# Padding by zero rows, last chunks routed singly, and expert weights read on ACT's queue

## The chip, the core and the metric

The kernel runs on one NeuronCore of a Trainium2 chip. The metric is the device time of one execution in microseconds (us). Its engines run their own instruction streams and meet at semaphores: PE (matmul), DVE (elementwise), ACT (activations), POOL (here indirect DMA) and SP (starts most DMAs).

## What is computed

A graph layer over N = 3327 nodes (padded to NP = 3328, 26 tiles of 128) with H = 128 features, and behind it a layer of E = 8 experts of which each node takes two:

```python
x = x + gnn(layernorm(x), adj)            # two GRU cells and three attention heads over a 3327 x 3327 adjacency
xn = layernorm(x) * gamma + beta
top_vals, top_idx = top_k(xn @ Wr + br, 2)
w = softmax(top_vals)
for e in range(8):
    y_e = gelu(xn @ W1[e] + b1[e]) @ W2[e] + b2[e]      # 128 -> 256 -> 128
    y = y + y_e * w_full[..., e, None]
x = x + y
```

## The kernel before

The first 723 us read the adjacency in pieces and make the attention and the sums over neighbours. The change touches what comes after.

**Chunks.** The nodes go through the GRU cells in seven chunks c = 0 to 6 (256 nodes, then 512 each). Of every chunk PE makes the edge products (`edge`), the attention sum (`attend`), turns the result of the chunk before (`turn_nodes`) and makes the node products (`node`). ACT makes the gates (`edge_gates` L817, L818, `node_gates` L832, L833) and the tanhs (L858, L862). DVE makes candidate (L1294, L1296) and `mix` (L1303 to L1305) for both cells, then the sum of the two (L1453).

**Routing.** SETS groups the chunks, (0,1), (2,3), (4,5), (6): `due(c, ago)` gives the set whose last chunk is `ago` back. `nodes_kept` (L1316, L1322) adds a chunk's result to x and takes its statistics; `deviations` (L1330 to L1347) makes a set's inverse deviations; ACT's `rows_normed` (L840) writes the normed rows of a set, twice each, for the scatter; PE's `raw_logits` (L1852) makes the router logits; DVE's `route` (L1365 to L1397) finds the two best experts; ACT's `weigh` (L849, L850) makes the two gate weights; PE's `ranks` and DVE's `place` (L1406 to L1411) give each row its slot in its expert's region of `sorted_dram`; POOL scatters the rows (L611), one instruction of 128 rows each, 52 in all. When all slots are known DVE makes the dispatch tables (L1465 to L1509): for each of 33 batches its expert, its first row, masks for rows past the expert's end, and its b1.

**Batches.** 33 batches of 256 rows. SP loads two numbers of the tables into registers (L542, L543), starts the read of the expert's W1 (L547) and of the rows (L548), a ring of NX = 6. DVE masks the rows and their ids four batches ahead (`batch_masked`, L1516, L1518). PE turns the rows (L1891), multiplies by W1 (L1901) and, three batches behind the turn, by W2 (L1914); ACT copies the turned rows (L874) and makes gelu (L883); DVE adds b2 (L1527), POOL scatters the results to `y_dram` (L617), two instructions a batch. All W2 and b2 lie in SBUF from the start.

**End.** SP reads both results of each node back in three pieces (PIECES), DVE adds each, times its gate weight, to x (L1543), and SP writes the output (L558).

The loops of the chunks set each engine's order; on ACT `rows_normed` and `weigh` stand behind the second tanh of a chunk, ahead of the next chunk's gates.

## Time and profile before

| | us |
|---|---|
| median of 3 runs | 1023.62 (1022.31 to 1024.62) |
| profiled execution | 1028.6 |
| its span | 1026.9 |
| busy in the span: PE, DVE, ACT, POOL | 875.1, 709.7, 609.8, 142.4 |

The span is shown in stages. In a row of a timeline the first number is the start in the span, the second the length; the bracket says how long the engine idled before, and what ended it. SP's register instructions are in no busy time.

### The profile page before, as it was taken

To read this page: it belongs to the slowest core of one execution; us is meant where nothing else is said; L and a number is where in the kernel's file an instruction comes from. 1 tells how busy PE (TensorE), PEld (TensorE's weight loads), DVE (VectorE), ACT (ScalarE), POOL (GpSimd) and SP (SyncE) were. 2 spreads that over 40 slices of the span, in tenths; PEclk is the share of its full clock that TensorE was granted. 3 is DMA by queue.
4 is the path that set the end of the run, shared out by engine and by line. 5 is a ranking of instruction groups with operands and counts; after the bars stand their busy time and mean duration, and the time that the engine had idled before them with its cause. 6 is when DMAs were issued, how large, how long until landed. Compare 5 with 4: busy or idle time off the path is not lost.

```text
span 1026.9 us, 10850 instructions
## 1 busy us (share of the span) xinstructions
PE 875.1 (85%) x2850; PEld 461.3 (45%) x2850; DVE 709.7 (69%) x1323; ACT 609.8 (59%) x883; POOL 142.4 (14%) x181
## 2 busy tenths in 40 slices
PE   5999999999699899999999999999999930476750
PEld 5634343466574344444444444444554520365640
DVE  6433333352799799999999999999478875223225
ACT  0655554521699788998989989989242421234320
POOL 0000000000010000010000010010004247255650
PEclk9999999999799999999999999999999965699975
DMA  9777767120189946545456475220600001344427
GB/s 277 269 266 266 247 233 255 63 85 16 23 218 331 318 146 167 123 115 137 115 144 188 114 167 120 82 102 1 198 1 24 20 29 52 90 123 118 117 73 202
DMA packets 118232, 144.70 MB, mean 141 GB/s; under 512 B 13600, under 2 KB 72642, under 8 KB 117282
## 3 DMA queue, kind: packets, MB, share of 16 engines
q1 hardware_dynamic: 114402, 136.29, 45.3%
q0 software_dynamic: 3776, 7.77, 2.2%
q8 instruction: 25, 0.41, 0.2%
q14 instruction: 29, 0.24, 0.1%
HBM read 120.75 MB, written 23.28 MB: 140 GB/s over the span
## 4 chain that ended last, share of the span: by engine, by line
PE 32%; issue 26%; DVE 22%; SPq 7%; DMA 4%; ACT 4%; DVEq 3%; POOL 1%; another core or an unknown queue 1%; ACTq 0%; POOLq 0%
PE psum L1626 15%; DVE work L1229 9%; PE psum L1743 5%; PE psum L1709 4%; DVE big L1238 3%; DMA big<-adj_cols_dram 2%; SPq L548 2%; DVEq L1229 2%; SPq L542 2%; SPq L543 1%; DVE big L1543 1%; PE psum L1609 1%; PE psum L1807 1%; ACT work L785 1%; SPq L547 1%
## 5 line engine op out<-in xcount | busy, mean ns | idle before, releaser
L1743 PE MATMUL psum<-big,h 128*128 128x512 f32 (+1 forms) x1092 | 445.2, 569 | 17.7 <-DVE big L1238 17.5
L1743 PEld LDWEIGHTS psum<-big,h 128*128 128x128 f32 x1092 | 206.7, 192 | 255.2 <-issue 178.6
L1238 DVE TENSOR_TENSOR big<-work,big 128x1536 f32<-128x1536 f32 (+1 forms) x182 | 299.4, 1645 | 9.1 <-ACT work L785 3.6
L783 ACT ACTIVATE work<-work,shift 128x1024 f32<-128x1024 f32 (+1 forms) x182 | 197.8, 1087 | 46.1 <-DVE work L1229 43.0
L1626 PE MATMUL psum<-big,h 128*128 128x512 f32 x312 | 146.3, 611 | 0.0
L1229 DVE TENSOR_SCALAR work<-rows,h 128x512 f32<-128x512 f32 x312 | 137.5, 484 | 3.7 <-POOLq L601 3.7
L785 ACT ACTIVATE work<-work,shift 128x512 f32<-128x512 f32 (+1 forms) x182 | 123.0, 676 | 0.0
L580 POOL TENSOR_SCALAR_AFFINE_SELECT big<-big 128x128 f32<-128x128 f32 x50 | 22.9, 459 | 642.3 <-DMA big<-adj_cols_dram 640.1
L779 ACT ACTIVATE work<-rows,h 128x512 f32<-128x512 f32 x156 | 110.2, 706 | 0.0
L1626 PEld LDWEIGHTS psum<-big,h 128*128 128x128 f32 x312 | 56.5, 191 | 68.7 <-issue 68.5
L657 ACT ACTIVATE work<-big 128x2048 bf16<-128x2048 f32 (+1 forms) x42 | 75.0, 1785 | 2.7
L986 DVE TENSOR_SCALAR rows<-big 128x2048 fp8e4<-128x2048 f32 x36 | 42.5, 1224 | 48.5 <-POOLq L593 48.3
L617 POOL DMA_INDIRECT y_dram<-rows x66 | 64.7, 980 | 60.5 <-DVE rows L1527 45.8
L611 POOL DMA_INDIRECT sorted_dram<-big x52 | 52.4, 1008 | 99.8 <-DVE big L1411 84.9
L1891 PE MATMUL psum<-ident,rows 128*128 128x128 f32 x66 | 15.8, 326 | 54.8 <-DVE rows L1518 43.6
L874 ACT ACTIVATE work<-psum,u_parts 128x256 f32<-128x256 f32 x33 | 18.6, 564 | 64.3 <-PE psum L1891 48.5
L1527 DVE TENSOR_TENSOR rows<-psum,rows 128x256 f32<-128x256 f32 x33 | 14.0, 425 | 46.4 <-PE psum L1914 33.0
L973 DVE TENSOR_TENSOR work<-work,psum 32x512 f32<-32x512 f32 (+1 forms) x7 | 4.5, 637 | 58.0 <-ACT work L672 58.0
L883 ACT ACTIVATE work<-psum,rows 128x256 f32<-128x256 f32 x66 | 27.6, 471 | 25.3 <-PE psum L1901 15.5
L1516 DVE TENSOR_TENSOR rows<-rows 128x258 int32<-128x258 int32 x33 | 14.1, 427 | 36.8 <-DMA rows<-sorted_dram 35.1
L1901 PE MATMUL psum<-work,rows 128*128 128x256 f32 x132 | 39.2, 425 | 0.0
L1914 PEld LDWEIGHTS psum<-rows,work 128*128 128x128 f32 x264 | 37.0, 207 | 4.6 <-issue 2.3
(268 smaller groups left out, 772.9 us busy)
## 6 DMA issues: line engine op xcount, KB each, us to landing
big<-adj_cols_dram SPq DMA_DIRECT2D x30, 2048.0 KB, 8.1
sorted_dram<-zeros SPq DMA_DIRECT2D x16, 838.5 KB, 14.5
big<-adj_cols_dram SPq DMA_DIRECT2D x9, 1024.0 KB, 7.1
big<-adj_cols_dram SPq DMA_DIRECT2D x6, 1536.0 KB, 6.6
rows<-stats_dram SPq DMA_DIRECT2D x1, 4608.0 KB, 27.9
rows<-sorted_dram SPq DMA_DIRECT2D x33, 129.0 KB
rows<-w_dram SPq DMA_DIRECT2D x33, 128.0 KB
rows<-stats_dram SPq DMA_DIRECT2D x1, 3840.0 KB, 21.1
```

Source lines behind the costliest of these rows:

```text
L611: nc.gpsimd.indirect_dma_start(out=sorted_dram[:, :], out_offset=bass.IndirectOffsetOnAxis(ap=slot_at[:, t, k:k + 1], axis=0), in_=rows_ou ...
L617: nc.gpsimd.indirect_dma_start(out=y_dram[:, :], out_offset=bass.IndirectOffsetOnAxis(ap=where_i[:, n, k:k + 1], axis=0), in_=y_sb[:, n % ...
L657: nc.scalar.activation(unused[:, 0:t1 - t0, 0:w], cols_of(c, t0, t1), ACT.Relu, scale=-1.0, accum_out=negative[:, NQ * c + g:NQ * c + g + ...
L779: nc.scalar.activation(place, row_of(c, LAST), ACT.Relu, bias=h[:, bass.ds(t, 1), H + SCORES + LAST]).then_inc(g_relu, 1)
L783: nc.scalar.activation(both, both, ACT.Exp, bias=shift[:, 0:1], scale=-1.0)
L785: nc.scalar.activation(place, place, ACT.Exp, bias=shift[:, 0:1], scale=-1.0).then_inc(g_e, 1)
L986: nc.vector.tensor_scalar(place, cols_of(c, t0, t1), 0.0, None, ALU.is_gt, saturate=False)\
L1229: last = nc.vector.tensor_scalar(wexp[:, (n + k) % SLOTS, i, 0:w], row_of(c, i), h[:, bass.ds(t, 1), H + i], 0.0, ALU.subtract, ALU.max)
L1238: nc.vector.tensor_tensor(wadj[:, k % 2, :, 0:w], wexp[:, (n + k) % SLOTS, :, 0:w], ring[:, bass.ds(place, 1), 0:w].broadcast_to([128, HEA ...
L1626: last = nc.tensor.matmul(bank[2 + c % 2][:, 0:w], h[:, t, 0:H], cols_of(c, t, t + 1).squeeze(1), start=t == 0, stop=t == TILES - 1)
L1709: last = nc.tensor.matmul(bank[6 + c % 2][0:STAT * LH, 0:w], weights[k][:, t - PREP * k, 0:STAT * LH], mask_of(t, c), start=t == 0, stop=t ...
L1743: done = nc.tensor.matmul(sums[i], h[:, t, 0:H], wadj[:, t % 2 if v == "plain" else 0, i, 0:w], start=t == 0, stop=t == TILES - 1)
```

## The change

Three things. First, padding: `sorted_dram` gets 256 more rows, all of it is zeroed before, and a batch that runs past its expert's rows reads zero rows; their id 0 becomes a row of a spare part at the front of `y_dram` by one small max on DVE (`batch_where`). The masks and the tables for them go; the gate weight travels as one more column of each row (ROW = 130 numbers), so that the end adds only. Second, SETS is (0,1), (2,3), (4), (5), (6); in a chunk of DVE's loop `nodes_kept` and `route` come between the halves, `place` and `deviations` behind the sum. Third, W1, W2, b1 and b2 of an expert are packed in one array of 128 x 515 numbers, and ACT starts its read six batches ahead (`weights_read`), so that SP reads rows alone. W2's product is made turned, ACT adds b2 as it copies it out (`batch_kept`), and PE turns it back (`batch_back`); DVE multiplies by the gate weight. Cut to its core:

```diff
-SETS = ((0, 1), (2, 3), (4, 5), (6,))
-ROW = H + 1
+SETS = ((0, 1), (2, 3), (4,), (5,), (6,))
+ROW = H + 2
-NX = 6
...
+NX = 8
...
-NY = 6
+NY = 4
...
-        PIECES = ((0, 9), (9, 18), (18, TILES))
+        PIECES = ((0, 6), (6, 15), (15, TILES))
...
+        LAST_SET = len(SETS) - 1
+        ROUTED_IN = [bank[4 + g - (LAST_SET - 1)] if g >= LAST_SET - 1 else bank[2] for g in range(len(SETS))]
...
             sp.wait_ge(tables_ready, 1)
             for n in range(BATCHES):
-                at = sp.value_load(row_i[0:1, n:n + 1], min_val=0, max_val=E * NP - BATCH)
-                e = sp.value_load(expert_i[0:1, n:n + 1], min_val=0, max_val=E - 1)
+                at = sp.value_load(row_i[0:1, n:n + 1], min_val=0, max_val=E * NP)
                 if n >= NX:
-                    sp.wait_ge(b_turned, n - NX + 1)
-                    sp.wait_ge(b_hid, n - NX + 1)
-                sp.dma_start(w1_ring[:, n % NX, :], w1[bass.ds(e, 1), :, :].squeeze(0)).then_inc(b_in[n % NX], 16)
+                    sp.wait_ge(b_y, n - NX + 1)
                 sp.dma_start(batch[:, n % NX, :, :], sorted_dram[bass.ds(at, BATCH), :]
                              .rearrange("(k p) f -> p k f", p=128)).then_inc(b_in[n % NX], 16)
...
             for g, (t0, t1) in enumerate(OF_SET):
                 pool.wait_ge(l_slots, g + 1)
                 pool.wait_ge(n_normed, g + 1)
+                pool.wait_ge(l_weights, g + 1)
...
             for n in range(BATCHES):
+                pool.wait_ge(b_where, n + 1)
                 pool.wait_ge(b_y, n + 1)
...
+                if due(c, 2) is not None:
+                    weigh(due(c, 2))
                 if due(c, 1) is not None:
                     rows_normed(due(c, 1))
-                if due(c, 2) is not None:
-                    weigh(due(c, 2))
...
+            def batch_kept(n):
+
+                act.wait_ge(b_down, n + 1)
+                if n >= 2:
+                    act.wait_ge(b_back, n - 1)
+                nc.scalar.activation(y_t[:, n % 2, :], bank[4 + n % 2][:, 0:BATCH], ACT.Identity, bias=b2_of[:, n % NX, :])\
+                    .then_inc(b_kept, 1)
+
+            def weights_read(n):
+
+                e = act.value_load(expert_i[0:1, n:n + 1], min_val=0, max_val=E - 1)
+                if n >= NX:
+                    act.wait_ge(b_y, n - NX + 1)
+                nc.scalar.dma_start(w_ring[:, n % NX, :], experts[bass.ds(e, 1), :, :].squeeze(0)).then_inc(b_in[n % NX], 16)
+
+            AHEAD = 6
             act.wait_ge(tables_ready, 1)
+            for n in range(AHEAD - 3):
+                weights_read(n)
             for n in range(-3, BATCHES):
+                if n + AHEAD < BATCHES:
+                    weights_read(n + AHEAD)
                 if n + 3 < BATCHES:
                     batch_in(n + 3)
                 if 0 <= n + 2 < BATCHES:
                     batch_gelu(n + 2)
+                if 0 <= n + 1 < BATCHES:
+                    batch_kept(n + 1)
...
                     mix(c, 1)
+                    if c >= 1:
+                        nodes_kept(c - 1)
...
+                if due(c, 2) is not None:
+                    route(due(c, 2))
+                if c == NCH:
                     nodes_kept(c - 1)
-                if due(c, 2) is not None:
-                    place(due(c, 2))
-                if due(c, 1) is not None:
-                    deviations(due(c, 1))
...
                     nc.vector.tensor_tensor(temporary(c, 3), temporary(c, 3), temporary(c, 6), ALU.add).then_inc(dve_mixed, 1)
+                if due(c, 2) is not None:
+                    place(due(c, 2))
+                if due(c, 1) is not None:
+                    deviations(due(c, 1))
...
+            nc.vector.tensor_scalar(row_i, b_row, float(E * NP), None, ALU.min).then_inc(tables_ready, 1)
+
+            def batch_where(n):
+
                 dve.wait_ge(b_in[n % NX], 32 * (n // NX + 1))
-                order.done(nc.vector.tensor_tensor(here, here, keep_i[:, n, :].unsqueeze(2).broadcast_to([128, SIDES, ROW]),
-                                                   ALU.bitwise_and))
-                nc.vector.tensor_tensor(where_i[:, n, :], here[:, :, H], dump_i[:, n, :], ALU.bitwise_or)\
-                    .then_inc(b_masked, 1)
+                nc.vector.tensor_tensor(where_i[:, n, :], batch[:, n % NX, :, H], spare_at[:, n, :], ALU.max)\
+                    .then_inc(b_where, 1)
 
             def batch_y(n):
 
-                e = dve.value_load(expert_i[0:1, n:n + 1], min_val=0, max_val=E - 1)
-                dve.wait_ge(b_down, n + 1)
+                dve.wait_ge(b_back, n + 1)
                 if n >= NY:
                     dve.wait_ge(b_out[n % NY], 16 * SIDES * (n // NY))
-                nc.vector.tensor_tensor(y_sb[:, n % NY, :, :],
-                                        bank[5 + n % 2][:, 0:SIDES * H].rearrange("p (k d) -> p k d", k=SIDES),
-                                        b2_of[:, bass.ds(e, 1), :].broadcast_to([128, SIDES, H]), ALU.add).then_inc(b_y, 1)
-
-            for n in range(-4, BATCHES):
-                if n + 4 < BATCHES:
-                    batch_masked(n + 4)
-                if n >= 0:
-                    batch_y(n)
+                for k in range(SIDES):
+                    last = nc.vector.tensor_scalar(y_sb[:, n % NY, k, :], bank[6 + n % 2][:, 128 * k:128 * (k + 1)],
+                                                   batch[:, n % NX, k, H + 1:ROW], None, ALU.mult)
+                last.then_inc(b_y, 1)
+
+            for n in range(BATCHES):
+                batch_where(n)
+                batch_y(n)
 
             for q, (t0, t1) in enumerate(PIECES):
                 dve.wait_ge(c_in[q], 32)
-                for k, weight in enumerate((w_first, w_second)):
-                    for t in range(t0, t1):
-                        last = nc.vector.scalar_tensor_tensor(out=x_kept[:, t, :], in0=y_of[k][:, t, :],
-                                                              scalar=weight[:, t:t + 1], in1=x_kept[:, t, :], op0=ALU.mult,
-                                                              op1=ALU.add)
+                for k in range(2):
+                    last = nc.vector.tensor_tensor(x_kept[:, t0:t1, :], x_kept[:, t0:t1, :], y_of[k][:, t0:t1, :], ALU.add)
                     if k == 0:
                         order.done(last)
...
-                if 2 <= c <= NCH + 1:
+                if 2 <= c < NCH:
                     raw_logits(c - 2)
...
+                if c == NCH:
+                    raw_logits(c - 1)
                 if due(c, 2) is not None:
                     ranks(due(c, 2))
+                if c == NCH - 1:
+                    raw_logits(c - 1)
...
-                e = pe.value_load(expert_i[0:1, n:n + 1], min_val=0, max_val=E - 1)
                 pe.wait_ge(b_act, n + 1)
+                if n >= 2:
+                    pe.wait_ge(b_kept, n - 1)
+                for a in range(HALVES):
+                    last = nc.tensor.matmul(bank[4 + n % 2][:, 0:BATCH], w2_of[a][:, n % NX, :], act_h[:, n % 3, a, :],
+                                            start=a == 0, stop=a == HALVES - 1)
+                last.then_inc(b_down, 1)
+
+            def batch_back(n):
+
+                pe.wait_ge(b_kept, n + 1)
                 if n >= 2:
                     pe.wait_ge(b_y, n - 1)
                 for k in range(SIDES):
-                    for a in range(HALVES):
-                        last = nc.tensor.matmul(bank[5 + n % 2][:, H * k:H * (k + 1)], act_h[:, n % 3, a, 128 * k:128 * (k + 1)],
-                                                w2_sb[:, bass.ds(e, 1), a, :].squeeze(1), start=a == 0, stop=a == HALVES - 1)
-                last.then_inc(b_down, 1)
-
+                    last = nc.tensor.transpose(bank[6 + n % 2][:, 128 * k:128 * (k + 1)], y_t[:, n % 2, 128 * k:128 * (k + 1)],
+                                               ident[:, :])
+                last.then_inc(b_back, 1)
+
             for n in range(-3, BATCHES):
                 if n + 3 < BATCHES:
                     batch_turned(n + 3)
                 if 0 <= n + 2 < BATCHES:
                     batch_hidden(n + 2)
+                if 0 <= n + 1 < BATCHES:
+                    batch_down(n + 1)
                 if n >= 0:
-                    batch_down(n)
+                    batch_back(n)
...
```

On DVE, before, at the end of chunk 4, set 1's deviations (L1347 is their last instruction), then the node half (L1294 to L1453), then the route of set 1 (from L1376):

```order
L1347 SCALAR_TENSOR_TENSOR stats<-stats 128x8
L1294 SCALAR_TENSOR_TENSOR work<-psum,u_parts,work 128x512
L1296 SCALAR_TENSOR_TENSOR work<-psum,u_parts,work 128x512
L1303 TENSOR_TENSOR work<-h_t,work 128x512
L1304 TENSOR_TENSOR work<-work 128x512
L1305 TENSOR_TENSOR work<-work 128x512
L1453 TENSOR_TENSOR work<-work 128x512
L1376 TENSOR_TENSOR big<-psum,diag_of 128x64
L1377 TENSOR_TENSOR big<-big,psum 128x64
```

After, at the end of chunk 4 as well, the node half is L1320 to L1479, and the deviations begin at L1355:

```order
L1320 SCALAR_TENSOR_TENSOR work<-psum,u_parts,work 128x512
L1322 SCALAR_TENSOR_TENSOR work<-psum,u_parts,work 128x512
L1329 TENSOR_TENSOR work<-h_t,work 128x512
L1330 TENSOR_TENSOR work<-work 128x512
L1331 TENSOR_TENSOR work<-work 128x512
L1479 TENSOR_TENSOR work<-work 128x512
L1355 TENSOR_TENSOR stats<-bn 128x8
L1356 TENSOR_TENSOR stats<-bn 128x8
L1357 TENSOR_TENSOR stats<-bn 128x8
```

The deviations moved from ahead of the node half to behind the sum, and what came behind the sum before, the route, is no longer there.

On SP, one batch before: two register loads (L542, L543) and two reads (L547 of W1, L548 of rows):

```order
L542 TENSOR_LOAD rows
L542 ISA x2
L543 TENSOR_LOAD rows
L543 ISA x2
L547 ISA
L547 DMA rows<-w_dram 128x256
L548 ISA
L548 DMA rows<-sorted_dram 128x2x129
```

The last batch after, and the first read of the end (L555):

```order
L546 TENSOR_LOAD rows
L546 ISA x2
L549 ISA
L549 DMA rows<-sorted_dram 128x2x130
L555 DMA rows<-y_dram 128x6x128 x2
```

One register load and the read of W1 are gone from SP.

On ACT, from the last gate weights (L849, L850) into the batches before; L632 loads gelu's table, L874 is the copy of turned rows, L883 gelu, and each later batch is these two:

```order
L849 ACTIVATE big<-big 128x4
L850 ACTIVATE big<-big 128x4
L632 ACT_TABLE_LOAD
L632 ACTIVATE small<-zero_bf 128x1
L874 ACTIVATE work<-psum,u_parts 128x256 x2
L883 ACTIVATE work<-psum,rows 128x256 x2
L874 ACTIVATE work<-psum,u_parts 128x256
```

One batch after: register load and read of the weights (L901, L904), then copy, gelu, and the new copy of the turned result (L896):

```order
L901 TENSOR_LOAD rows
L901 ISA x2
L904 ISA
L904 DMA rows<-experts_dram 128x515
L878 ACTIVATE work<-psum,u_parts 128x256
L887 ACTIVATE work<-psum,rows 128x256 x2
L896 ACTIVATE work<-psum,rows 128x256
```

The weights' load and read stand ahead of the copy and gelu of each batch.

## Rows read from the trace of the kernel before

**Rows 1.** Of the page: the chain of work that ended last, by line

```profile
PE psum L1626 15%; DVE work L1229 9%; PE psum L1743 5%; PE psum L1709 4%; DVE big L1238 3%; DMA big<-adj_cols_dram 2%; SPq L548 2%; DVEq L1229 2%; SPq L542 2%; SPq L543 1%; DVE big L1543 1%; PE psum L1609 1%; PE psum L1807 1%; ACT work L785 1%; SPq L547 1%
```

**Rows 2.** Windows: us, busy us (count) PE, PEld, DVE, ACT, POOL; PEclk, DMA, GB/s

```profile
768.20:834.45 66.25, 56.51 (x191) 29.03 (x189) 56.08 (x174) 24.01 (x48) 28.11 (x27) 0.93 0.08 26
834.45:877.00 42.55, 5.28 (x27) 4.57 (x27) 23.86 (x117) 5.09 (x13) 24.32 (x26) 0.50 0.13 41
894.90:1001.40 106.50, 72.66 (x428) 63.04 (x426) 29.66 (x88) 39.73 (x88) 64.64 (x66) 0.89 0.37 108
```

**Rows 3.** Timeline of DVE, chunk 2: start, us, line, tiles, count [idle before]

```profile
759.69 0.17 DVE L1330 TENSOR_TENSOR stats<-bn 128x6 f32<-128x6 f32 x1
763.10 0.75 DVE L1294 SCALAR_TENSOR_TENSOR work<-psum,u_parts,work 128x512 f32<-128x512 f32 x1
767.51 0.69 DVE L1453 TENSOR_TENSOR work<-work 128x512 f32<-128x512 f32 x1
```

**Rows 4.** Timeline of ACT, chunks 2 and 3

```profile
760.48 0.68 ACT L833 ACTIVATE work<-psum,u_parts 128x512 f32<-128x512 f32 x1
765.20 3.05 ACT L840 ACTIVATE big<-big,stats 128x256 f32<-128x256 f32 x6
768.15 0.67 ACT L817 ACTIVATE work<-psum,u_parts 128x512 f32<-128x512 f32 x1
```

**Rows 5.** Timeline of DVE, from the last sum to the tables

```profile
833.76 0.69 DVE L1453 TENSOR_TENSOR work<-work 128x512 f32<-128x512 f32 x1
836.90 0.22 DVE L1376 TENSOR_TENSOR big<-psum,diag_of 128x64 f32<-128x64 f32 x1 [2.45 <-remote]
842.08 1.12 DVE L1316 SCALAR_TENSOR_TENSOR big<-psum,diag_of,big 128x128 f32<-128x128 f32 x4
845.51 0.16 DVE L1330 TENSOR_TENSOR stats<-bn 128x4 f32<-128x4 f32 x1
851.61 0.19 DVE L1376 TENSOR_TENSOR big<-psum,diag_of 128x32 f32<-128x32 f32 x1 [2.41 <-ACT big L850]
857.92 0.15 DVE L1467 COPY rows<-psum 128x8 f32<-128x8 f32 x1
863.85 0.20 DVE L1481 SCALAR_TENSOR_TENSOR rows<-rows 128x33 f32<-128x33 f32 x1
```

**Rows 6.** Timeline of POOL: first scatter, a sixth in a row, the next

```profile
894.86 0.96 POOL L617 DMA_INDIRECT y_dram<-rows  x1 [18.74 <-DVE rows L1527]
955.16 0.97 POOL L617 DMA_INDIRECT y_dram<-rows  x1 [0.30 <-issue]
958.21 0.96 POOL L617 DMA_INDIRECT y_dram<-rows  x1 [2.08 <-DVE rows L1527]
```

**Rows 7.** Timeline of SP, batches: reads issued, early and in a slow stretch

```profile
885.60 0.38 SPq L548 DMA_DIRECT2D rows<-sorted_dram  x1
887.29 0.34 SPq L547 DMA_DIRECT2D rows<-w_dram  x1
887.82 0.38 SPq L548 DMA_DIRECT2D rows<-sorted_dram  x1
952.08 0.01 SPq L548 DMA_DIRECT2D rows<-sorted_dram  x1
957.24 0.36 SPq L548 DMA_DIRECT2D rows<-sorted_dram  x1
```

**Rows 8.** Timeline of ACT, batches: input copy and gelu back to back

```profile
947.82 0.56 ACT L874 ACTIVATE work<-psum,u_parts 128x256 f32<-128x256 f32 x1 [2.18 <-remote]
948.28 0.83 ACT L883 ACTIVATE work<-psum,rows 128x256 f32<-128x256 f32 x2
```

**Rows 9.** Windows, same columns as rows 2: the end, behind 1017

```profile
1017.00:1020.00 3.00, 0.00 (x0) 0.00 (x0) 3.00 (x13) 0.00 (x0) 0.00 (x0) 0.50 0.29 87
```

**Rows 10.** Timeline of DVE: the additions of the end

```profile
1009.11 14.12 DVE L1543 SCALAR_TENSOR_TENSOR big<-rows,big 128x128 f32<-128x128 f32 x52 [14.94 <-DMA rows<-y_dram]
```

**Rows 11.** Of the page, groups: line, form, count | busy, mean ns | idle

```profile
L1238 DVE TENSOR_TENSOR big<-work,big 128x1536 f32<-128x1536 f32 (+1 forms) x182 | 299.4, 1645 | 9.1 <-ACT work L785 3.6
```

190 lines of the change are left out of this document (80 added, 110 removed).

## The prediction

> **What bounds the kernel now.** I read the chain of work first [rows 1]: PE, issue and DVE lead it over the whole span, but all that the change touches lies behind 768 us of the profiled execution (span 1026.9 us; it took 1028.6 us, 5.0 over the median of 1023.62). So I cut that end into its stages by windows [rows 2] and asked of each what sets its length.
>
> 768.2 to 834.45, GRU chunks 3 to 6: DVE is busy 56.08 of 66.25 us, so 10 us are left for two short waits on a tanh in each of four chunks. This is a chain of DVE instructions with little slack.
> 834.45 to 877, the last routing and the dispatch tables: DVE 23.86, POOL 24.32 us of 42.55 us, in turn [rows 2].
> 877 to 1001.4, the 33 batches of the experts: no engine is full; POOL has 64.64 us in 106.5, with 66 scatters [rows 2]. SP, whose instructions the busy times leave out, has 33 row reads to issue there; the reads stand 2.22 us apart early and 5.16 us apart at 952 [rows 7].
> The end, 25.5 us: 52 additions of DVE, 14.12 us in a row, between the reads and the output DMA [rows 10].
>
> **1. The chunk loop in its new order: +25.4 us up to the last sum.** Before, `deviations` of a set is ahead of the node half of a chunk, and ACT's `rows_normed` comes when DVE is still mixing. Now `place` and `deviations` stand behind the sum, the last DVE work of a chunk. ACT takes instructions in order, and `rows_normed` stands ahead of the next chunk's edge gates. So where a set has its deviations, ACT can start rows only after DVE is through with the chunk, and DVE can start the next chunk only after rows and gates.
> The price is in rows: `rows_normed` of 6 tiles to the gates behind it is 768.15-765.20 = 2.95 us, the two gates 1.25 (0.67 each, the second 0.57 later) [rows 4]; so 4.4 us of idle DVE with a hop after set 0. By tiles (0.49 us each [rows 4]) set 1 with 8 costs 5.4, set 2 with 4 costs 3.4. In chunk 4 PE's router logits wait for `place` of set 0, which is now late, and they stand ahead of the attention product of that chunk: what DVE has beside them (candidate, mix, nodes kept) is shorter than logits, attention, copy, node product and gates one after the other, and I put the wait at another 4.4, as after set 0, an estimate. Sum 17.6 us of idle that was not there.
> The work between the sum of chunk 2 and that of chunk 6 grows too: deviations of set 0 come in (763.10-759.69 = 3.4 us [rows 3]), and the route of set 2, now chunk 4 alone, comes in ahead of the last sum (4.8: the 6.3 us of route and place of a 4-tile set, 851.61 to 857.92, less 1.5 for the place [rows 5]). +8.2 us.
> Against it the sum of chunk 2, at 768.2 before [rows 3], comes earlier, since the deviations (3.4) left its way; but its gates end at 761.2 [rows 4], so it gains 1.9. Last sum: 766.3 + 66.25 + 8.2 + 17.6 = 858.4; walked chunk by chunk I get 859.9, and I take that. Before it was 834.45 [rows 5]: **+25.4**. Bounds: 8.2-1.9 = +6 if nothing idles, +29 if each hop takes the 2.4 us that two of [rows 5] show.
>
> **2. Behind the last sum: -8.1 us.** Before, DVE waits 2.45 and 2.41 us there, routes 8 tiles and 4 tiles, and needs 23.5 us to the tables' first instruction [rows 5]; POOL then has 24 scatters left and SP goes on 42.7 us after the sum, at 877.2. Now only 4-tile sets are left, of which one is routed already. DVE: place 1.3, deviations 3.7 (845.51 to the wait), route 4.8, nodes kept and place 3.4 (842.08 to 845.51), deviations 3.7, route and place 6.3 = 23.2 us [rows 5]. POOL's last 8 scatters then take 8 x 1.27 = 10.2 us (about 0.97 and 0.30 each [rows 6]) and one lands: 34.6 us after the sum. The tables are shorter, 5.9 us (857.92 to 863.85) instead of 19 [rows 5], and lie beside the scatters, so their 13 us earn nothing here: the scatters end last, where before tables and scatters ended together. SP starts at 859.9 + 34.6 = 894.5, before 877.2. **1 and 2 together: +17.3** (from -2 to +21 by the bounds of 1).
>
> **3. Start of the batches: -5.7 us.** 17.7 us lie between 877.2 and the first result's scatter at 894.86 [rows 6]. PE turns batch 3 ahead of the first second product, so four batches must be issued: one is 2.22 us on SP now, of which the row read's issue is 0.54 and two value loads and the weight read the rest; the pair of value loads between a row read and the next weight read is 887.29-885.60-0.38 = 1.31 [rows 7]. One value load and one read is 1.2 us, and four save 4 x 1.02 = 4.1. Mask and spare steps on DVE go, one turn back by PE and one ACT step come in. I take 12 us (11 to 14). The first weights are read beside the scatters.
>
> **4. The batch loop: -12.5 us.** Four engines could pace it.
> - POOL: 66 scatters at 1.27 = 84 us, unchanged; 106.5 were used [rows 2, 6].
> - ACT: input copy to the end of gelu 949.11-947.82 = 1.29 us [rows 8], one more copy of the same 128x256 shape (0.46 to 0.56 [rows 8]), and the value load and DMA that SP loses, 1.2 by SP's rows: 2.5 us when that copy runs beside the value load, 2.95 when it doesn't. No row shows ACT issuing a DMA; I take 2.85, nearer to the serial sum, since three waits on PE lie in it.
> - PE: it loses a value load and four short products and gains two turns, near 2.2 us. DVE: under 1.5 us.
> - The slow stretches. Six scatters without a pause (0.30 us between them) run from 948.60 to 956.13, and the next starts at 958.21, after 2.08 us of waiting for DVE [rows 6]. Beside that run SP's row reads fall from 2.22 to 5.16 us apart (952.08 to 957.24) [rows 7]: SP is slow from the third scatter of the run on and recovers a microsecond after its end. The stage has eight such runs. So POOL's own speed starves what feeds it: at 33 x 2.54 = 84 us of scatters the loop takes 106.5.
> With ACT at 2.85 a pair of scatters mostly waits for its batch, and the stretches get rare: 33 x 2.85 = 94 us. Bounds 84 (POOL) and 106.5 (as before, by the same row). The Trainium skill, "DMA: Bandwidth & Descriptors", section "Issuing engines are not separate DMA queues", says that reads started from several engines interleave on the same 16 DMA engines, and that spreading them only saves the issue time on the sequencer. No run here has a read on ACT's queue yet. By that rule the move of the weights could win SP's issue time at most, and ACT pays for it: rival A.
>
> **5. The end: -2.7 us.** The reads of the results, 3.4 MB, fill the DMA queues until about 1017 (87 GB/s behind it [rows 9]). DVE's 52 additions begin at 1009.11, run 14.12 us [rows 10], and the last output takes 3.7 (1023.2 to 1026.9). Now the last piece is 11 tiles, two adds of 128x1408; at 1645/1536 ns per element (the 128x1536 add [rows 11]) they are 3.0 us, behind reads that still end at 1017, and the output of 11 instead of 8 tiles takes some 4.2: 1024.2 instead of 1026.9. Bounds 0 (another output is still in the queue) to -4.
>
> Zero fills (15 and 14 for 16 and 13), one early load less and the row one float wider: nothing, they lie beside the stages ahead of 768 us, where the page shows DMA and PE busy with other work; if that cover is gone, one fill's issue.
>
> **Sum.** 17.3 - 5.7 - 12.5 - 2.7 = -3.6 us: 1028.6 - 3.6 = 1025.0 for a profiled run, 1023.62 - 3.6 = **1020.0 us** for the median.
>
> **Rivals.**
> A. The slow stretches stay: POOL still gets runs of work, and ACT's own value loads and reads lie in them, so a batch takes 3.23 us as before (106.5/33). Then term 4 is 0, and the time 1023.62 + 8.9 = 1032.5. For it: the runs come from POOL being slower than what feeds it, and POOL isn't changed. Against it: SP, which the chain runs through in the batches [rows 1], gets less than half of the work. This is the case on the other side: it decides from a period of 2.96 us on (33 x 2.96 = 97.6, which is 8.9 under 106.5).
> B. The stretches vanish, since SP was what they hit: POOL's 84 us, term 4 -22.5, the sum -13.6, time 1010. For it: SP's 2.22 us is the only feeder that grows in them by rows.
> C. The new order costs little, because ACT and PE find other work to do in the waits: term 1 near its lower bound of +6, so terms 1 and 2 are -2, the sum -23, time 1001. Against it: DVE's 56 of 66 us leave no place for a wait.
> D. ACT is hit as SP is: in a slow stretch SP takes 5.16 us for the ten instructions of a batch, 0.5 each, and ACT gets five of them, ahead of the gelu and in order: 2.6 us in place of 1.2. With half the stage in such stretches a batch takes 2.85 + 0.7 = 3.55 us, 117 in all; term 4 is +10.5, the sum +19.4, time 1043. Against it: no instruction of ACT shows longer in those stretches [rows 8].
> E. The change does not do what it says: padding and weights would have to take more issue than they free. D holds the part of it that can happen here.
>
> **How the numbers follow.** Forecast (1013 to 1026) 0.40, A (1026 to 1036) 0.30, B 0.12, C 0.07, D 0.11. I call a change within 0.2% (2 us) the same, about what this kernel's measurement can tell. Faster: 0.29 of the forecast, B and C: 0.48. Same: 0.11 of the forecast and 0.02 of A: 0.13. Slower: 0.28 of A and D: 0.39. The range 1004 to 1036 leaves out D, most of C and the upper edge of A, about 2 in 10. Cases of both signs hold most of the chance; the forecast's own range is 1013 to 1026.
>
> **What would show it.** In the profile after: the last sum of the GRU at 855 to 864, with idle DVE of 3 to 6 us ahead of the first candidate of chunks 3, 5 and 6, released by ACT's edge gates; row reads from 890 to 898, tables done before the last scatter; the first result's scatter 12 us later; scatters in pairs, 2.85 us a pair, ACT the busiest feeder; last adds of 3 us. Wrong, if DVE doesn't idle there (1), if the tables end last (2), if POOL runs sixes with gaps of 2 us (4, rival A) or never waits (B).

## The result, and the profile after

The changed kernel takes 1034.68 us (median of 4 runs, 1033.75 to 1036.12), the kernel before beside it 1023.05 us: ratio 1.0113, 95% interval 1.0095 to 1.0130. It is slower by 1.1%, where 0.35% faster was forecast. A second set of runs gives 1.0106 [1.0078, 1.0133]. The profiled execution took 1036.12 us (span 1034.4), 7.5 us more than that of before; the rest of the 11.6 between the medians is that the execution of before lay 5.5 us above its median, that of after only 1.4.

The chunks. From the timeline of the kernel after: DVE's waits, ACT between chunks 2 and 3, PE in chunk 4 (start, us, line; in brackets the idle time before and what ended it; L1320 to L1479 are the former L1294 to L1453, L844 the former L840):

```profile
771.44 3.06 ACT L844 ACTIVATE big<-big,stats 128x256 f32<-128x256 f32 x6 [6.33 <-DVE stats L1372]
774.41 0.67 ACT L821 ACTIVATE work<-psum,u_parts 128x512 f32<-128x512 f32 x1
775.68 0.75 DVE L1320 SCALAR_TENSOR_TENSOR work<-psum,u_parts,work 128x512 f32<-128x512 f32 x1 [4.27 <-ACT work L822]
793.63 1.03 PE L1842 MATMUL psum<-big,h 128*128 128x8 f32 x8 [0.90 <-DVE big L1436]
795.41 4.52 PE L1795 MATMUL psum<-rows,u_parts 128*128 128x512 f32 x6
801.11 0.69 DVE L1329 TENSOR_TENSOR work<-h_t,work 128x512 f32<-128x512 f32 x1 [5.50 <-ACT work L862]
820.71 0.75 DVE L1320 SCALAR_TENSOR_TENSOR work<-psum,u_parts,work 128x512 f32<-128x512 f32 x1 [5.25 <-ACT work L822]
845.72 0.75 DVE L1320 SCALAR_TENSOR_TENSOR work<-psum,u_parts,work 128x512 f32<-128x512 f32 x1 [3.29 <-ACT work L822]
860.96 0.69 DVE L1479 TENSOR_TENSOR work<-work 128x512 f32<-128x512 f32 x1
```

Read the first three rows together: ACT stood idle until DVE's last deviation (L1372), then wrote rows for 3 us, then made the gates, and DVE idled 4.27 us for them. The same happens behind sets 1 and 2 (5.25, 3.29). In chunk 4 PE's logits (L1842) wait for a place (L1436), and the tanh that hangs on them costs DVE 5.50. The last sum ends at 861.65, where [rows 5] has 834.45.

What lies behind it, from the windows (us; then busy us and count of PE, PEld, DVE, ACT, POOL; PEclk, DMA, GB/s; compare [rows 2]):

```profile
861.65:895.70 34.05, 4.87 (x27) 4.59 (x27) 22.27 (x122) 6.24 (x14) 23.26 (x24) 0.50 0.25 79
895.70:909.60 13.90, 9.62 (x39) 7.84 (x40) 0.84 (x4) 5.96 (x13) 0.00 (x0) 0.66 0.52 135
909.60:1011.40 101.80, 76.16 (x359) 60.55 (x357) 21.41 (x95) 51.35 (x120) 63.88 (x66) 0.91 0.51 143
1011.40:1034.40 23.00, 0.00 (x0) 0.00 (x0) 7.88 (x6) 0.00 (x0) 0.00 (x0) 0.50 0.84 225
```

The batch loop still takes 101.8 us, though SP's and DVE's work in it shrank. The timeline of the kernel after, all engines, shows POOL's last scatter of sorted rows, its first of results, and one run of six (L621) with what stood beside it:

```profile
893.70 0.97 POOL L614 DMA_INDIRECT sorted_dram<-big  x1 [0.31 <-issue]
909.62 0.96 POOL L621 DMA_INDIRECT y_dram<-rows  x1 [14.95 <-DVE rows L1513]
...
951.48 0.96 POOL L621 DMA_INDIRECT y_dram<-rows  x1 [2.61 <-DVE rows L1513]
953.64 0.38 PE L1915 MATMUL psum<-ident,work 128*128 128x128 f32 x2
954.06 0.61 DVE L1522 TENSOR_SCALAR rows<-psum,rows 128x128 f32<-128x128 f32 x2 [2.31 <-issue]
955.81 0.38 PE L1915 MATMUL psum<-ident,work 128*128 128x128 f32 x2
957.84 0.97 POOL L621 DMA_INDIRECT y_dram<-rows  x1 [0.30 <-issue]
959.99 0.61 DVE L1522 TENSOR_SCALAR rows<-psum,rows 128x128 f32<-128x128 f32 x2 [5.25 <-PE psum L1915]
961.36 0.97 POOL L621 DMA_INDIRECT y_dram<-rows  x1 [2.55 <-DVE rows L1513]
```

PE's turn back (L1915) at 953.64 is taken up by DVE as soon as it ends, at 954.06. The next ends at 956.19, but DVE starts on it at 959.99, 3.8 us later and 1.2 us after POOL's run of six is over (958.81). So POOL finds nothing at 958.81 and waits 2.55 us, as in [rows 6]. Here the loop's scatters stand in runs of 6 to 12 with waits of 1.4 to 2.9 us behind them. From the first scatter's start to the last one's are 100.7 us; 65 steps of 1.27 us are 82.6 of them, and the rest, 18 us, are POOL's waits. Before, the rest was 23 us (105.5 - 82.6).

The additions of the end, from DVE's timeline, two instructions in place of the last of 52 [rows 10]:

```profile
1026.76 3.28 DVE L1533 TENSOR_TENSOR big<-big,rows 128x1408 f32<-128x1408 f32 x2 [2.09 <-DMA rows<-y_dram]
```

### The profile page after: what moved, and what is told of

The parts are those of the page before. It is cut to its first block, busy times and chain, and to the rows that moved or that the text cites. A ratio compares the mean times of both kernels' runs of the same rounds, so it can differ in the third digit from the quotient of the medians.

```text
span 1034.4 us, 10510 instructions
## 1 busy us (share of the span) xinstructions
PE 889.5 (86%) x2787; PEld 464.6 (45%) x2787; DVE 695.1 (67%) x1306; ACT 623.1 (60%) x918; POOL 142.3 (14%) x182
## 4 chain that ended last, share of the span: by engine, by line
PE 38%; issue 23%; DVE 23%; ACT 5%; DMA 5%; DVEq 3%; SPq 1%; another core or an unknown queue 1%; POOL 0%; ACTq 0%; POOLq 0%
PE psum L1614 15%; DVE work L1255 9%; PE psum L1731 5%; PE psum L1697 4%; PE psum L1894 3%; DVE big L1264 3%; PE psum L1905 3%; DMA big<-adj_cols_dram 2%; DVEq L1255 2%; PE psum L1597 1%; ACT work L789 1%; PE psum L1555 1%; DMA h_t<-x_t_dram 1%; PE psum L1795 1%; PE psum L1885 1%
## 5 line engine op out<-in xcount | busy, mean ns | idle before, releaser
L1522 DVE TENSOR_SCALAR rows<-psum,rows 128x128 f32<-128x128 f32 x66 | 20.1, 346 | 82.1 <-PE psum L1915 46.2
L621 POOL DMA_INDIRECT y_dram<-rows x66 | 63.9, 968 | 52.8 <-DVE rows L1513 33.7
L1894 PE MATMUL psum<-work,rows 128*128 128x256 f32 x132 | 39.8, 429 | 8.3 <-ACT work L878 6.4
L1905 PE MATMUL psum<-work,rows 128*128 128x256 f32 x132 | 36.4, 400 | 5.3 <-ACT work L887 4.7
L1697 PE MATMUL psum<-rows,work 128*126 128x512 fp8e4 (+1 forms) x168 | 35.0, 364 | 0.0
L844 ACT ACTIVATE big<-big,stats 128x256 f32<-128x256 f32 x26 | 13.3, 589 | 35.7 <-DVE stats L1372 28.1
L887 ACT ACTIVATE work<-psum,rows 128x256 f32<-128x256 f32 x66 | 27.7, 474 | 11.1 <-PE psum L1894 8.2
```

What stands on the lines that cost most here:

```text
L621: nc.gpsimd.indirect_dma_start(out=y_dram[:, :], out_offset=bass.IndirectOffsetOnAxis(ap=where_i[:, n, k:k + 1], axis=0), in_=y_sb[:, n % ...
L1697: last = nc.tensor.matmul(bank[6 + c % 2][0:STAT * LH, 0:w], weights[k][:, t - PREP * k, 0:STAT * LH], mask_of(t, c), start=t == 0, stop=t ...
L1894: last = nc.tensor.matmul(bank[2 + n % 2][:, a * BATCH:(a + 1) * BATCH], w1_of[a][:, n % NX, :], turned[:, n % 3, :], start=True, stop=True)
L1905: last = nc.tensor.matmul(bank[4 + n % 2][:, 0:BATCH], w2_of[a][:, n % NX, :], act_h[:, n % 3, a, :], start=a == 0, stop=a == HALVES - 1)
```

## Experiments

Each edit is against the kernel after unless said. Ratios are to the kernel before on the same chip. The marks are of each run's profiled execution; two executions of the kernel before differ by 3 us in the last sum and by 2 in the loop, so small differences of marks are read within one execution. "Loop" is from the first to the last result scatter's start.

| run | ratio [95%] | last sum ends | first row read | first result | loop |
|---|---|---|---|---|---|
| before | 1 | 834.5 | 880.6 | 894.9 | 105.5 |
| before again | | 837.7 | 882.8 | 896.9 | 103.3 |
| after | 1.0113 [1.0095, 1.0130] | 861.7 | 897.2 | 909.6 | 100.7 |
| after again | 1.0106 [1.0078, 1.0133] | 861.3 | 897.9 | 910.2 | 102.2 |
| chunk loop alone | 1.0156 [1.0123, 1.0190] | 859.1 | 895.6 | 909.2 | 102.0 |
| chunk loop undone | 0.9999 [0.9983, 1.0015] | 835.6 | 883.2 | 895.8 | 104.9 |
| single sets, old order | 1.0016 [0.9998, 1.0035] | 846.5 | 883.8 | 896.0 | 102.5 |
| deviations back | 1.0128 [1.0107, 1.0148] | 864.3 | 901.4 | 913.4 | 103.0 |
| rows behind gates | 1.0019 [0.9999, 1.0038] | 853.6 | 889.3 | 900.9 | 104.3 |
| old loop, weights first | 0.9937 [0.9917, 0.9957] | 832.5 | 874.4 | 886.0 | 102.9 |
| single sets, weights first | 0.9987 [0.9970, 1.0003] | 843.9 | 879.9 | 891.9 | 102.0 |
| results by SP, not sorted | 0.9812 [0.9785, 0.9838] | 860.9 | 896.4 | | |
| weights on SP | 1.0168 [1.0140, 1.0197] | 858.6 | 895.0 | 909.9 | 104.3 |
| POOL paused | 1.0209 [1.0173, 1.0244] | 859.9 | 896.0 | 908.3 | 109.6 |
| short pause | 1.0119 [1.0087, 1.0150] | 860.4 | 896.2 | 908.6 | 102.7 |

### Which part costs: the chunk loop, or the rest

Undone, the rest kept:

```diff
-SETS = ((0, 1), (2, 3), (4,), (5,), (6,))
+SETS = ((0, 1), (2, 3), (4, 5), (6,))
 # DVE's loop, PE's raw_logits, ACT's weigh and rows_normed: order of the kernel before
```

> The changed kernel with sets, order of the chunk loop on DVE, ACT and PE, and the PSUM bank as before; padding, ACT's weights and the end as changed. Theory: the chunk loop with its routing costs 18.6 us up to SP's first read of rows, and the batches and the end gain the rest: 1034.7 - 18.6 = 1016, 7 below the kernel before. Rival, the batch part is worth nothing in a run that isn't the profiled one of before: 1023.

Measured 0.9999: the last sum is back at 835.6, and with it the whole loss. The complement, the kernel before with the new sets and order of the chunk loop and nothing else:

```diff
 # the kernel before
-SETS = ((0, 1), (2, 3), (4, 5), (6,))
+SETS = ((0, 1), (2, 3), (4,), (5,), (6,))
 # DVE's loop, PE's raw_logits, ACT's weigh and rows_normed: order of the kernel after
```

> The kernel before with the new SETS and the new order of the chunk loop alone; masks, tables, weights and batches as before. Theory (the whole loss lies in the chunk loop, and the other two parts of the change give nothing net): last sum at about 861, seven tens of a us more than the changed kernel at most; ratio to the kernel before 1.008 to 1.014. Rival (the loss comes from the loop and the new batch part together, for instance since the shorter tables no longer cover the last scatters): last sum at 861 too, but the tables of 19 us end behind the scatters, first row read at 900 or later, ratio above 1.016. Second rival (the loop is paid back later): ratio under 1.005.

Measured 1.0156, between theory and rival and with an interval that touches both. The marks decide against the rival: rows are read at 895.6, not at 900 or later. So the loop costs 1.6%, and the rest is worth some 0.4% on top of it (the intervals of this run and of after overlap a little), but 0.0% without it. What eats the rest's gain in the old order was open at this point.

### Sets or order

```diff
-                if due(c, 2) is not None:
-                    weigh(due(c, 2))
                 if due(c, 1) is not None:
                     rows_normed(due(c, 1))
+                if due(c, 2) is not None:
+                    weigh(due(c, 2))
 # new SETS kept; DVE's loop and PE's raw_logits in the order of the kernel before
```

> The changed kernel with the old order of the chunk loop (deviations ahead of the node half, ACT's rows behind the gate weights, route and place as before) but the new sets, chunks 4 and 5 and 6 routed one by one. Theory (the order costs, the single sets don't): ratio to the kernel before 0.994 to 1.003, last sum at 836 to 842 since one more set's deviations and route come ahead of it, and fewer scatters left behind it. Rival (the single sets cost by themselves, one more chain of deviations, rows, logits, route and place): ratio 1.004 to 1.012, last sum at 845 or later.

The ratio is the theory's, the marks are not: the last sum comes at 846.5, 11 us later than with the old sets. From there to the first row read are 37.3 us, where it was 47.6; less is left to route and to scatter (24 scatters instead of 27). The single sets move work ahead of the last sum and get it back behind it.

Now two parts of the order, singly. Deviations ahead of the node half again:

```diff
                     nodes_kept(c - 1)
+                if c < NCH and due(c, 1) is not None:
+                    deviations(due(c, 1))
...
-                if due(c, 1) is not None:
+                if c >= NCH and due(c, 1) is not None:
                     deviations(due(c, 1))
```

> The changed kernel with one move undone: in chunks 2 to 6 DVE makes a set's deviations ahead of the node half again; place stays behind the sum. Theory: ACT's rows_normed stands ahead of the next chunk's edge gates, so deviations behind the sum idle DVE by 4.27, 5.25 and 3.29 us ahead of the candidates of chunks 3, 5 and 6. They go: the last sum comes some 12.8 us earlier (849 instead of 861.6), SP starts as much earlier, time 1034.7 - 12.8 = 1022. The 5.5 us in chunk 4 (router logits behind place) stay. Rival, the waits are only shifted to POOL's scatters or PE: less than 6 us, 1029 or more.

A miss: 1.0128, no gain. The three waits for the gates shrink, but others come. From the timeline of this run, DVE and PE:

```profile
834.89 1.03 PE L1844 MATMUL psum<-big,h 128*128 128x8 f32 x8 [1.90 <-DVE big L1436]
836.67 4.52 PE L1797 MATMUL psum<-rows,u_parts 128*128 128x512 f32 x6
842.38 0.69 DVE L1329 TENSOR_TENSOR work<-h_t,work 128x512 f32<-128x512 f32 x1 [6.19 <-issue]
```

PE's logits still wait for a place behind the sum, the attention product stands behind them, and DVE idles 6.19 us for the tanh of chunk 6. And set 2's deviations now lie beside POOL's scatters and take 8.3 us (850.99 to 859.29), where those of a set of the same size take 3.7 in the kernel after (862.76 to 866.44; last section). So moving the deviations alone gives nothing: the place stays late, and what the three waits gave back goes to it and to the slowed deviations.

ACT's rows behind the next chunk's edge gates and tanh:

```diff
                     nc.scalar.activation(temporary(c, 1), temporary(c, 1), ACT.Tanh).then_inc(act_etanh, 1)
+                if c < NCH and due(c, 2) is not None:
+                    rows_normed(due(c, 2))
...
-                if due(c, 1) is not None:
+                if c >= NCH - 1 and due(c, 1) is not None:
                     rows_normed(due(c, 1))
```

> The changed kernel with its DVE order, but ACT runs rows_normed of a set behind the next chunk's edge gates and first tanh instead of ahead of them (chunks 3, 5, 6). Theory: the order on ACT alone makes the three idle times, so they go here too: 1034.7 - 12.8 = 1022, as in the run with the deviations moved back. Rival, the late deviations themselves are the cost (the node gates or the scatters then wait for ACT's rows): the gain is under half of that, 1028 or more.

Measured 1.0019: 0.94%, or 9.6 us of the expected 12.8, is back with one move on ACT, and the last sum is 8.1 us earlier. DVE no longer waits ahead of the first candidates of chunks 3, 5 and 6. That the in-order rows ahead of the gates held the loop is shown. The order isn't free yet; from PE's timeline of this run:

```profile
821.98 0.24 PE L1853 MATMUL psum<-big,rows 128*128 128x64 bf16 x1 [6.54 <-DVE big L1424]
822.14 2.06 PE L1772 MATMUL psum<-support,big 128*128 128x512 f32 x2
829.08 1.02 PE L1768 MATMUL psum<-h_t,big 128*128 128x512 f32 x2
```

`ranks` waits 6.54 us for the route that now lies between the halves, and behind that idle time PE's pairs take 2.06 us instead of 1.02: the granted clock is 0.50 from 822.1 to 825.9, the lower of its two levels (1.2 of 2.4 GHz), and 1.00 again from 827.4.

### What ate the gain of the rest: a wait for the gate weights

With the gate weight in the row, POOL's scatters wait for ACT's `weigh` too. With the chunk loop undone that wait ends last. From the timeline of "chunk loop undone", DVE's place, ACT and POOL:

```profile
844.05 0.17 DVE L1436 CAST big<-big 128x16 int32<-128x16 f32 x1
847.60 2.08 ACT L844 ACTIVATE big<-big,stats 128x256 f32<-128x256 f32 x4 [10.93 <-DVE stats L1372]
849.58 0.20 ACT L853 ACTIVATE big<-big 128x8 f32<-128x8 f32 x1
850.68 0.96 POOL L614 DMA_INDIRECT sorted_dram<-big  x1 [10.40 <-ACT big L854]
```

The weights of set 2 (128x8) stand behind the rows of set 3, for which ACT waited 10.93 us. DVE's place of that set was done at 844.22, 6.5 us before POOL starts. The last run of 24 scatters starts 15.0 us after the last sum; before it was 11.4, released by DVE. One more move of the change, taken up again, takes the wait away:

```diff
 # chunk loop undone, and:
+                if due(c, 2) is not None:
+                    weigh(due(c, 2))
                 if due(c, 1) is not None:
                     rows_normed(due(c, 1))
-                if due(c, 2) is not None:
-                    weigh(due(c, 2))
```

> Sets, bank and order of the chunk loop as in the kernel before, the rest as in the changed kernel, except that ACT makes the gate weights ahead of the next set's normed rows, as the changed kernel has it. Theory (the gate weight that travels in the row makes POOL wait for ACT's weights, which in the old order stand behind the rows of the next set; this ate what padding and the end gave): the last run of sorted scatters starts 3 to 5 us earlier than in the run with the old order, 11 to 12 us after the last sum instead of 15.0; first row read at 878 to 881; ratio to the kernel before 0.994 to 0.998. Rival (the wait is covered, the padding part simply gives nothing): first row read at 882 or later, ratio 0.999 to 1.002.

Measured 0.9937, faster than both kernels. The run of scatters starts earlier after the last sum than the theory had it (11 to 12 us), and rows are read at 874.4 instead of 878 to 881. From its timeline, ACT and POOL:

```profile
836.47 0.22 ACT L853 ACTIVATE big<-big 128x8 f32<-128x8 f32 x1 [2.94 <-issue]
841.37 0.96 POOL L614 DMA_INDIRECT sorted_dram<-big  x1 [4.21 <-DVE big L1436]
```

The run now starts 8.9 us after the last sum (841.37 - 832.49), released by DVE's place. The single sets with the same move:

> The changed kernel's single sets in the old order, with ACT's gate weights ahead of the next set's normed rows. Theory: POOL's starts released by ACT's weights go, first row read 1 to 4 us earlier than 883.8, ratio 0.996 to 1.000. Rival (with single sets the path runs through DVE and the number of scatters left, so nothing moves): ratio 1.000 to 1.003.

Measured 0.9987, as the theory had it, but 0.5% behind the run without single sets: rows are read 36.0 us after the last sum instead of 42.0, and the last sum is 11.4 us later. So here the sets cost some 5 us. By these ratios the change is, in this order of steps: padding, packed weights and weights first -0.63% (-6.4 us), single sets +0.50% (+5.1), the rest of the order +1.26% (+12.9). No run has the new order with the old sets, so the last two parts aren't separated in the other order of steps.

### What paces the batch loop

Results written by SP in the order of the batches, in place of POOL's scatters (the sorting back to nodes is left out):

```diff
+            def written(n):
+                sp.wait_ge(b_y, n + 1)
+                for k in range(SIDES):
+                    at = 2 * NP + n * BATCH + 128 * k
+                    sp.dma_start(y_dram[at:at + 128, :], y_sb[:, n % NY, k, :]).then_inc(b_out[n % NY], 16)
...
-                    nc.gpsimd.indirect_dma_start(
-                        out=y_dram[:, :], out_offset=bass.IndirectOffsetOnAxis(ap=where_i[:, n, k:k + 1], axis=0),
```

> The changed kernel, but the results of each batch go to y_dram by two plain writes of SP instead of POOL's two indirect scatters; the rows land in the order of the batches, which leaves out the sorting back to nodes. Bytes, waits and the ring of four results stay. Theory: PE's semaphores come late while POOL issues scatters back to back, and that makes the batch loop 100.7 us; without the scatters it is paced by ACT and SP at 2.4 to 2.6 us a batch, 80 to 86 us, and the time falls by 15 to 20, to 1015 to 1020. Rival: the waits come from the ring of four results, the DMA traffic or ACT's reads; then the loop stays at 98 us or more and the time within 5 of the changed kernel's.

The run takes 1003.49 us, less than the 1015 to 1020 expected. A batch takes 2.15 to 2.2 us instead of 3.1, although SP has two writes more to issue in each. From the windows of this run:

```profile
915.00:975.00 60.00, 59.40 (x323) 51.04 (x321) 18.59 (x83) 45.72 (x108) 0.00 (x0) 1.00 0.81 214
```

PE is busy for 59.40 of 60 us: without the scatters it is PE that sets the pace, not ACT and SP as expected. But this run takes away two things at once, the 2.54 us that POOL itself needs for a pair of scatters and the late signals of PE beside them. It shows that the scatters set the loop's pace, and not how the two share in it; in the kernel after the waits are the 18 us named above.

The ring of four results (six before) isn't what DVE waits for in the kernel after. By the trace's records of semaphores the landing that DVE checks before it writes a result had come at least 0.69 us earlier, each of the 29 times. DVE's waits there end with PE's signal wherever the record has it.

Weights' reads on SP again, ACT free of them:

```diff
+                e = sp.value_load(expert_i[0:1, n:n + 1], min_val=0, max_val=E - 1)
...
+                sp.dma_start(w_ring[:, n % NX, :], experts[bass.ds(e, 1), :, :].squeeze(0)).then_inc(b_in[n % NX], 16)
 # and weights_read is gone from ACT
```

> The changed kernel with the packed weights read by SP again, ahead of each row read (value load and DMA taken from ACT, 1.1 us a batch there). Theory: ACT isn't what paces the loop, POOL's runs are; loop 99 to 105 us, time within 3 of the changed kernel's. Rival: value load and DMA on ACT cost the loop what I left to it; without them it falls under 95 us, and the time by more than 6.

Measured 1.0168: 5.6 us worse than after, where a difference of at most 3 was expected; the loop of 104.3 is as expected. The first result comes 14.9 us behind the first row read instead of 12.4. So ACT's reads were not the cost (rival D falls), and moving them gained 5.6 us. How much of that is SP's issue time, and how much that ACT starts the first weights before SP reads rows (888.29 against 897.22 in the kernel after), isn't separated. The Trainium skill, "DMA: Bandwidth & Descriptors", section "Issuing engines are not separate DMA queues", says that starting DMAs on several engines saves only the time on the sequencer. The 5.6 us don't contradict that, but by themselves they don't show it.

Two selects of POOL, about 1.1 us, behind each pair of scatters:

```diff
+                for t in range(2):
+                    order.done(nc.gpsimd.affine_select(
+                        out=zeros[:, 0:128], in_=zeros[:, 0:128], compare_op=ALU.not_equal, fill=0.0, base=0,
+                        pattern=[[-1, 128]], channel_multiplier=1))
```

> The changed kernel with two small POOL instructions (affine selects on a 128x128 tile of zeros, some 0.6 to 0.7 us) behind each pair of result scatters. Theory: it is the unbroken run of scatters that holds PE's semaphores; a short pause in each pair lets them through, so POOL no more waits 2 to 3 us after every third pair, and the loop is 33 x 3.2 = 105 us, 2 to 6 longer than the changed kernel's: 1037 to 1041. Rival: POOL's own pace is what counts and the waits stay: 100.7 + 33 x 0.65 = 122 us, 1056.

POOL's waits for DVE vanish, but it needs 3.36 us for a batch by itself, and the loop is longer, 109.6 us where 105 was expected. DVE then waits for the landing of older scatters, as the waits of this run from 920 to 1000 show (us in total, times, longest):

```profile
DVE rows L1526 <- DMA y_dram<-rows: 64.5, 23, 6.0
```

So this run shows only that the others keep up with 3.36 us; it doesn't tell whether a break sets PE's signals free. One memset in place of the selects, 0.5 us between pairs:

```diff
+                order.done(nc.gpsimd.memset(zeros[:, :], 0.0))
```

> The changed kernel with one small memset on POOL (0.21 us for a tile like this) behind each pair of result scatters, where the longer pause of 1.1 us had ended all of POOL's waits of over 0.8 us. Theory: any break in the run lets PE's semaphores through; a pair then takes 2.54 + some 0.4 us, the batch loop is 95 to 98 us instead of 101.7, and the time falls by 4 to 7, to 1028 to 1031. Rival: so short a break is not enough; the waits of 2 to 3 us stay and the loop is 105 to 115 us, the time 1038 or more.

Ratio 1.0119, as after; waits of 2 us stay behind every third or fourth pair. That any break suffices falls. POOL's waits of over 1.2 us add up to 12.8 us instead of 17.6, but the pause costs 0.2 us a pair, some 7 in all. The same line in four other kernels:

> The kernel with sets and chunk loop as before and the rest as changed (1.0 of the kernel before in the first call), with the short pause of POOL behind each pair. Theory: the two are independent, the loop falls from 104.9 to 96, the time to 0.991 to 0.994 of the kernel before, 1014 to 1018. Rival: pause too short, 1.003 or more.

> The changed kernel with ACT's rows_normed behind the next gates (1.0019 of the kernel before in the first call) and the short pause of POOL. Theory: 104.3 us of loop become 96, so 0.993 to 0.996 of the kernel before, 1016 to 1020; 3 to 6 us above the one with the chunk loop undone, since SP's first row read comes 6 us later. Rival: pause too short, 1.005 or more.

> The kernel before with nothing but the short pause of POOL behind each pair of result scatters. Theory: the same runs of scatters pace its batch loop, so that falls from 103 to 106 us to 95 to 98 as well, and the time to 0.992 to 0.995 of the kernel before, 1015 to 1018: the batch part of the change then was aimed at what did not bound the loop. Rival: before, it is SP with its ten instructions a batch that paces the loop; the pause only adds to it, and the time is 1.0 of the kernel before or more.

> The first kernel of this call with one memset of POOL behind each pair of result scatters. Theory (the two gains are in different stages and add): ratio 0.992 to 0.996. Rival (the short pause gave nothing of itself, its 0.997 was the spread of the old loop): the same as the first kernel of this call within 0.001.

Loop undone: 0.9972 [0.9952, 0.9991]; rows behind gates: 1.0031 [1.0005, 1.0058]; before: 1.0032 [1.0010, 1.0054]; old loop with weights first: 0.9923 [0.9902, 0.9944], the lowest ratio of a run that computes everything, though not clear of the same kernel without the pause. Against the same kernels without it that is -0.3, +0.1, +0.3 and -0.1%: the pause has no effect of one sign. The loops take 102.6, 104.6, 108.4 and 101.1 us. The first three miss their theories. The fourth lies in its range, but so does its kernel without the pause.

The two plain repeats, for the spread of the marks:

> The kernel before once more, for another profiled execution: the first took 1028.6 us, 5.6 over its median. Theory: the 5 us are in its batch loop, as more or longer slow stretches: here the loop (first to last scatter of results) takes 101 to 103 us instead of 106.5. Rival: they are spread over the span, and the loop takes 106 again.

> The changed kernel as it is, beside the kernel before on the chip of this call, since the kernel before read 1026.4 on the last chip and 1023.05 on the first. Theory: the ratio stays, 1.0113 of the kernel before, and the batch loop (first to last result scatter) takes 100 to 104 us. Rival: the ratio was of one chip; 1.005 or less.

Before again took 1028.55 us with a loop of 103.3, where the first execution had 105.5 from start to start (106.5 with the last scatter itself); its last sum comes 3.2 us later. So the time over the median isn't in the loop alone. After again has the ratio and the loop that were expected.

## Why the prediction was wrong, step by step

Its sum was -3.6 us against a profiled execution; that sum came out at +7.5, so the terms miss by 11.1 us. (Between the medians 1020.0 was put and 1034.68 measured. The other 3.6 us are that the profiled execution of before lay 5.0 us above its median, that of after 1.4.) The stages are cut as in the prediction: last sum, SP going on, first result, last result, end.

1. **Chunk loop, +25.4: right.** Measured +27.2 (24 against the second execution of before), with idle times of 4.27, 5.50, 5.25 and 3.29 us where 4.4, 4.4, 5.4 and 3.4 were put. Reading an in-order engine's queue and pricing the work ahead of the awaited instruction was enough.
2. **Behind the last sum, -8.1: right.** The last scatter ends at 894.67 and has landed at 895.84, by the record of its semaphore. That lets SP go on, 34.2 us after the sum where 34.6 were put: -8.6. Of the wait that the weight in the row adds, nothing was said: in the kernel after it costs nothing, because the weights were moved ahead of the rows, and the runs show that this move is what makes the rest of the change pay.
3. **Start of the batches, -5.7: oversized.** From there to the first result are 13.8 us, not 12: -3.9. The 4.1 us of SP's issue time came (its first reads stand 1.2 us apart, at 897.22, 898.42 and 899.60); the further 1.6 put for DVE's steps did not.
4. **The batch loop, -12.5: the step that failed.** It took ACT's own work, 2.85 us a batch, for the pace, and expected scatters in pairs with rare slow stretches. Measured is -4.7 (106.5 to 101.8), and only -2.9 by the mean of two executions of each kernel (104.4 to 101.5). POOL's runs of six and more stayed, with up to 2.9 us behind them. What was missed is that the slow stretches reach whatever feeds POOL, by way of PE's late signals, and not SP's ten instructions alone: taking work off SP leaves POOL as it was. The kernel before had it already: a second product of PE that ended at 953.39 signals at 957.36, 1.2 us after POOL's run of six was over. DVE's waits for that product are 33.0 us of its loop, the largest of its waits there.
5. **The end, -2.7: right.** 25.5 to 23.0 us; the last pair of adds took 3.28 where 3.0 was put.

Term 4 misses by 7.8 of the 11.1 us, terms 1 and 3 by 1.8 each; the rest nearly cancel. Rival A had the stretches stay because POOL is slower than what feeds it, which is what happened; its other part, that ACT's reads lie in them and cost, falls with the weights on SP. That its 1032.5 is near 1034.68 is partly luck: it put the loop at no gain, and the 4.7 us that the loop did give are made up by the misses of terms 1 and 3 and by the spread of the executions. B falls by the trace (POOL waits), C by the idle times of DVE, D by the weights on SP.

## What to carry to other kernels

When an engine works in order, place each instruction by who waits for it: one move on ACT gave back 0.9%, another 0.6%, with the same work. When the slow stretches of a loop coincide with one engine's run, ask which signals cross that run before you take the pacing from the other engines' own work; measure it by taking that engine out, and remember that its own work goes with it. Test the parts of a change singly, and their complements: here a gain and a loss of two parts had hidden each other.

## What the runs showed of the hardware

In the later part of a run of POOL's result scatters, the end of a PE instruction reaches the engine that waits for it late. This is from the trace's records of semaphores; the ends of PE's instructions are modelled. In the run from 951.48 to 958.81 three of PE's signals up to 955.13 come within 0.02 us of the end. Then the turn back that ended at 956.19 signals at 959.97. Three more signals, for work of PE that had ended at 956.41, 957.28 and 958.14, follow from 960.02 to 960.14, within 0.2 us of the landing of POOL's own last scatters (up to 960.07). PE itself went on meanwhile: its next products start at 956.25 and 957.11. The run ahead of this one ends with PE's signals at 950.04 to 950.19. The Trainium skill, "SBUF — State Buffer", section "Who interferes with whom", has PE and ACT never wait on anyone, and only DVE and GpSimd (POOL) share a port. That is said of ports; here it is a signal of PE that comes 3.8 us late.

DVE is slow beside some runs of sorted scatters, too. From DVE's timeline of "deviations back", beside 16 scatters of POOL:

```profile
854.23 0.17 DVE L1363 TENSOR_SCALAR stats<-stats 128x4 f32<-128x4 f32 x1 [0.54 <-issue]
854.94 0.17 DVE L1364 CAST stats<-stats 128x4 f32<-128x4 int32 x1 [0.54 <-DVE stats L1363]
```

In this stretch each instruction waits 0.54 us for the one before it. But in the kernel after DVE's tables (884.1 to 887.6) lie beside the same kind of run, with no such wait. Which runs slow whom, and whether it is POOL's instructions or the transfers they start, stays open: the run without scatters took both away.
